# Tokens sorted by expert on the chip, and the experts' matmuls run over 15 tiles of 128 slots

### Which function is being tuned?

```python
xn = layernorm(x)                                    # [8, 512, 128]
q, k, val = heads(xn * gamma + beta)                 # Wq, Wk, Wv and biases
AC = einsum('bihd,bjhd->bhij', q + u, k)
BD = relative_shift(einsum('bihd,jhd->bhij', q + v, pe @ Wpos))
attn = softmax((AC + BD) / sqrt(128)) @ val
probs = softmax(xn @ Wr); top_probs, top_idx = top_k(probs, 2)
cw = zeros(n, 8).at[rows, top_idx].add(top_probs / top_probs.sum())
for e in range(8):
    x1, x3 = split(xn @ W13[e])                      # W13: [8, 128, 688]
    ffn = ffn + cw[:, e:e+1] * ((silu(x1) * x3) @ W2[e])   # W2: [8, 344, 128]
out = x + attn @ Wf + bf + ffn
```

### What was edited?

A token's slots are counted on TensorE (a product of the picks with a triangle of ones) and planned on VectorE. GpSimd writes each token's row, already split in two halves, to the two slots that it has in device memory (`xs`) with indirect DMAs; slots are sorted by expert, and each expert's begin at a multiple of 128, so that 15 tiles of 128 always suffice. The experts' weights are split by ScalarE and GpSimd in the first steps and all written back to device memory (`ws`); each tile then fetches the weights of the expert that owns it by an indirect DMA. The jobs are 12 (four batches of up to four tiles, three blocks of F), the down projections 8. Their results go to device memory (`ys`), are gathered back by token, weighed by ScalarE and added by GpSimd. The routing itself computes the same picks and weights.

```diff
-    JOBS = E * FT
+    TILES = TOPK * T + E - 1
+    BATCHES = -(-TILES // T)
+    JOBS = BATCHES * FT
+    EW = 2 * F + FT * D
...
-    JOB_AT = (0, 3, 5, 8, 11, 14, 17, 19, 21, 22, 24, 27, 28, 30, 33, 35, 37, 38, 40, 43, 46, 49, 52, 55)
-    DOWN_AT = (12, 14, 18, 20, 25, 27, 31, 34, 37, 40, 42, 44, 50, 52, 59, 61)
+    JOB_AT = (21, 22, 24, 27, 28, 30, 37, 38, 40, 43, 46, 47)
...
-    WARM_AT = {10: 14}
     LAST = UNITS + 1
-    W13_AT = {2: 1, 9: 2, 18: 3, 22: 4, 29: 5, 35: 6, 43: 7}
-    W2_AT = {5: 0, 13: 1, 20: 2, 26: 3, 32: 4, 38: 5, 45: 6, 53: 7}
+    SPLIT_AT = {0: 1, 1: 2, 2: 3, 4: 4, 5: 5, 7: 6, 9: 7}
+    PREFIX_AT = 8
+    PLAN_AT = (9, 10, 11)
+    SCATTER_AT = {11: (0, 1, 2, 3), 12: (4, 5, 6, 7)}
+    FETCH_AT = {13: (0, 1), 14: (2, 3), 17: (4, 5), 18: (6, 7), 29: (8, 9), 30: (10, 11), 35: (12,), 36: (13,), 37: (14,)}
+    XS_AT = {19: 0, 25: 1, 35: 2, 41: 3}
+    GATHER_AT = {54: (0, 1, 2, 3), 55: (4, 5, 6, 7)}
+    WEIGH_AT = 56
...
+        ws = nc.dram_tensor("ws", [E * P, 2 * EW], F16).ap()
+        xs = nc.dram_tensor("xs", [TILES * P, 2 * D], F16).ap()
+        ys = nc.dram_tensor("ys", [TILES * P, D], F32).ap()
...
+        ring = sb("ring", [P, WSLOTS, 2 * EW], F16)
+        stage = ring[:, WR:WSLOTS, :].bitcast(F32)
+        xrow = sb("xrow", [P, T, 2 * D], F16)
         hb = sb("hb", [P, HB, S])
         x3c = sb("x3c", [P, S])
...
+        def down_tiles(b, half):
+            for t in range(half * T // 2, min((half + 1) * T // 2, in_batch(b))):
                 yield t, y_ps[:, t * D:(t + 1) * D]
...
-                if e >= WST:
-                    sp.wait_ge(s["w13_lo"], e - WST + 1)
-                    sp.wait_ge(s["w2_lo"], 2 * (e - WST + 1))
-                sp.dma_start(wstage[:, e % WST, :], W13[e]).then_inc(s_w[e], 16)
-                sp.dma_start(w2stage[:, e % WST, 0:FT - 1, :],
+                g = e % WR
+                if e >= WR:
+                    sp.wait_ge(s["split_lo"], e - WR + 1)
+                sp.dma_start(stage[:, g, 0:2 * F], W13[e]).then_inc(s_w[e], 16)
+                sp.dma_start(stage[:, g, 2 * F:2 * F + (FT - 1) * D].rearrange("p (f d) -> p f d", d=D),
                              W2[e, 0:(FT - 1) * P, :].rearrange("(f p) d -> p f d", p=P)).then_inc(s_w[e], 16)
-                sp.dma_start(w2stage[0:FW[-1], e % WST, FT - 1, :], W2[e, (FT - 1) * P:F, :]).then_inc(s_w[e], 16)
+                if e < WR:
+                    sp.wait_ge(s["stage_set"], 1)
+                sp.dma_start(stage[0:FW[-1], g, 2 * F + (FT - 1) * D:EW], W2[e, (FT - 1) * P:F, :]).then_inc(s_w[e], 16)
+
...
+            def write_expert(e):
+                sp.wait_ge(s["split_lo"], e + 1)
+                sp.dma_start(ws[e * P:(e + 1) * P, :], ring[:, e % WR, :]).then_inc(s_ws[e % WR], 16)
+
+            def read_slots(b):
+                n = in_batch(b)
+                if b == 0:
+                    sp.wait_ge(s["scattered"], 16 * TOPK * T)
+                else:
+                    sp.wait_ge(s["xs_mm"], b)
+                sp.dma_start(xrow[:, 0:n, :], xs[b * T * P:(b * T + n) * P, :].rearrange("(i p) c -> p i c", p=P)
+                             ).then_inc(s["rows_in_slots"], 16)
+
+            def write_results(b):
+                n = in_batch(b)
+                sp.wait_ge(s["y_scaled"], 2 * b + 2)
+                sp.dma_start(ys[b * T * P:(b * T + n) * P, :].rearrange("(i p) d -> p i d", p=P),
+                             ysb[:, 0:n, :]).then_inc(s["y_written"], 16)
 
...
-            sp.dma_start(order_bc[:, :], order.partition_broadcast(P)).then_inc(s["order_in"], 16)
-            for e in range(1, WST):
+            sp.dma_start(plan[:, :], order.partition_broadcast(P)).then_inc(s["order_in"], 16)
+            for e in range(1, WR):
                 load_expert(e)
             sp.dma_start(wf_sb[:, :], wf).then_inc(s["wf_in"], 16)
-
+            sp.wait_ge(s["zeros_set"], 1)
+            sp.dma_start(xs.rearrange("(p r) c -> p r c", p=P),
+                         zeros[:, 0:2 * D].unsqueeze(1).broadcast_to([P, TILES, 2 * D])).then_inc(s["slots_zeroed"], 16)
+
+            write_expert(0)
+            load_expert(4)
             write_scores(0)
+            write_expert(1)
+            load_expert(5)
+            write_expert(2)
+            load_expert(6)
+            write_expert(3)
+            load_expert(7)
             read_scores(0)
+            write_expert(4)
             write_scores(1)
+            write_expert(5)
             read_scores(1)
+            write_expert(6)
             write_scores(2)
-            load_expert(3)
+            write_expert(7)
             read_scores(2)
-            load_expert(4)
+            read_slots(0)
             write_scores(3)
             read_scores(3)
-            load_expert(5)
+            read_slots(1)
             write_scores(4)
             read_scores(4)
-            load_expert(6)
+            read_slots(2)
+            write_results(0)
             write_scores(5)
             read_scores(5)
-            load_expert(7)
+            write_results(1)
+            read_slots(3)
...
                                    ALU.subtract).then_inc(s["wpt_made"], 1)
 
-            def split_w13(e):
-                r = e % WR
...
+            def split_x():
+                pool.wait_ge(s["norm1"], 1)
+                rows = xrow[:, :, :].rearrange("p t (a d) -> p a t d", a=2)
+                pool.tensor_scalar(rows[:, 0], xn1[:, :, :], 1.0, 1.0, ALU.mult, ALU.mult).then_inc(s["xrow_hi"], 1)
+                pool.wait_ge(s["xrow_hi"], 1)
+                pool.tensor_tensor(rows[:, 1], xn1[:, :, :], rows[:, 0], ALU.subtract).then_inc(s["xrow_lo"], 1)
...
+            def split_low(e):
+                ge(pool, "split_hi", e + 1)
+                pool.tensor_tensor(ring[:, e % WR, EW:2 * EW], stage[:, e % WR, :], ring[:, e % WR, 0:EW],
+                                   ALU.subtract).then_inc(s["split_lo"], 1)
+
+            def scatter(i):
+                if i == 0:
+                    pool.wait_ge(s["planned"], 9)
+                    pool.wait_ge(s["slots_zeroed"], 16)
+                    pool.wait_ge(s["xrow_lo"], 1)
+                pool.indirect_dma_start(xs, bass.IndirectOffsetOnAxis(ap=slot_i[:, i:i + 1], axis=0),
+                                        xrow[:, i % T, :], None).then_inc(s["scattered"], 16)
+
+            def fetch(j):
+                if j == 0:
+                    pool.wait_ge(s["planned"], 14)
+                    for r in range(WR):
+                        pool.wait_ge(s_ws[r], 16 * (E // WR))
+                if j >= WSLOTS:
+                    b, i = divmod(j - WSLOTS, T)
+                    pool.wait_ge(s["down_mm"], 2 * b + i // 2 + 1)
+                pool.indirect_dma_start(ring[:, j % WSLOTS, :], None, ws,
+                                        bass.IndirectOffsetOnAxis(ap=owner_i[:, j:j + 1], axis=0)
+                                        ).then_inc(s_tile[j % WSLOTS], 16)
+
+            def gather(i):
+                if i == 0:
+                    pool.wait_ge(s["y_written"], 16 * BATCHES)
+                    pool.wait_ge(s["hidden_lo"], JOBS)
+                pool.indirect_dma_start(yg[:, i, :], None, ys,
+                                        bass.IndirectOffsetOnAxis(ap=slot_i[:, i:i + 1], axis=0)).then_inc(s["y_in"], 16)
+
+            def add_experts():
+                total = acc[:, :, :].rearrange("p t d -> p (t d)")
+                for k in range(TOPK):
+                    ge(pool, "y_weighed", T * (k + 1))
+                    ge(pool, "y_added", k)
+                    pool.tensor_tensor(total, total, yg[:, k * T:(k + 1) * T, :].rearrange("p t d -> p (t d)"),
+                                       ALU.add).then_inc(s["y_added"], 1)
 
             def turn_sum(p):
                 ge(pool, "angle_cos", p + 1)
@@ -387,21 +488,21 @@
                                    ALU.subtract).then_inc(s["angle_lo"], 1)
 
             def split_hidden(j):
...
-            def scale_expert(e, half):
-                ge(act, "down_mm", 2 * e + half + 1)
-                ge(act, "y_added", 2 * (e - 1) + half + 1)
-                if e == 0 and half == 0:
-                    act.wait_ge(s["cw_made"], 1)
-                for t, y in down_tiles(e, half):
-                    i = t % (T // 2)
-                    ins = act.activation(ysb[:, half, i * D:(i + 1) * D], y, ACT.Copy, scale=cw[:, t, e:e + 1])
-                ins.then_inc(s["y_scaled"], 1)
...
+                if b == 0:
+                    act.wait_ge(s["lg_mm"], 1)
+                ge(act, "linear_mm", FT * b)
+                act.activation(xnT[:, :, 0:n], y_ps[:, :].bitcast(F16).rearrange("p (a s) -> p a s", a=2)[:, :, 0:n],
+                               ACT.Copy).then_inc(s["xs_made"], 1)
+
+            def evac_results(b, half):
+                ge(act, "down_mm", 2 * b + half + 1)
+                if half == 0:
+                    ge(act, "y_written", 16 * b)
```

(159 more changed lines are left out.)

207 lines of the change are left out of this document (109 added, 98 removed).

### What did one profiled run look like?

The page is one execution under the profiler, slowest core; times in us unless marked ns, Lnnn a source line. Parts: engine busy times, 40 slices in busy tenths (PEclk is TensorE's granted clock), DMA queues, the critical chain, the costliest instruction groups (busy, mean ns, idle before and its releaser), DMA issues.

```text
span 202.8 us, 5163 instructions; the slowest of 8 cores (196.5 to 202.8 us)
## 1 busy us (share of the span) xinstructions
PE 181.0 (89%) x1824; PEld 121.9 (60%) x1824; DVE 154.9 (76%) x332; ACT 140.5 (69%) x262; POOL 127.2 (63%) x174
## 2 busy tenths in 40 slices
PE   7597898999797999998969999999899899998893
PEld 2243446665664667664656586765577577766782
DVE  0738987999969378958976977878968877789661
ACT  2664474899577665887659866867769756589761
POOL 8276038386737381989895985979796846355200
PEclk9969999999998799999999999999999999999998
DMA  5975015392796592507253517053204260000001
GB/s 134 252 205 204 0 83 130 102 286 32 132 251 138 115 319 91 208 1 268 45 208 107 207 42 272 3 209 94 116 5 164 45 208 2 3 2 0 3 3 52
DMA packets 8320, 24.05 MB, mean 119 GB/s; under 512 B 1192, under 2 KB 4456, under 8 KB 6248
## 3 DMA queue, kind: packets, MB, share of 16 engines
q1 hardware_dynamic: 8008, 23.45, 38.9%
q10 hardware_dynamic: 288, 0.28, 0.6%
HBM read 15.06 MB, written 8.67 MB: 117 GB/s over the span
## 4 chain that ended last, share of the span: by engine, by line
PE 43%; POOL 16%; DVE 13%; DMA 12%; issue 9%; ACT 5%; DVEq 0%; POOLq 0%; ACTq 0%
PE bank L757 7%; PE bank L715 6%; DMA scratch<-bdw 6%; PE bank L700 5%; PE bank L769 5%; PE bank L686 4%; DMA bdr<-scratch 4%; POOL hl L404 2%; DMA acc<-x 2%; PE bank L671 2%; PE bank L738 2%; POOL hh L401 2%; PE bank L674 2%; POOL xn L382 2%; PE bank L627 2%
## 5 line engine op out<-in xcount | busy, mean ns | idle before, releaser
L533 ACT ACTIVATE bdr<-bdr,nmax 128x512 f32<-128x512 f32 x64 | 46.3, 723 | 15.8 <-DVE nmax L987 15.1
L994 DVE TENSOR_TENSOR PTl<-bank,PTh 128x512 f16<-128x512 f32 x64 | 43.7, 685 | 1.5 <-ACT PTh L538 1.2
L538 ACT ACTIVATE PTh<-bank 128x512 f16<-128x512 f32 x64 | 37.7, 591 | 7.2 <-PE bank L715 6.8
L715 PE MATMUL bank<-tab,bdr 128*128 128x128 f32 x256 | 38.9, 275 | 0.6 <-ACT bdr L533 0.5
L757 PE MATMUL bank<-xnT,w 128*128 128x512 f16 (+1 forms) x144 | 36.4, 390 | 1.6 <-DVE placed L949 1.3
L715 PEld LDWEIGHTS bank<-tab,bdr 128*128 128x128 f32 x256 | 29.1, 140 | 10.3 <-issue 5.1
L987 DVE CUSTOM_DVE_ANT_0 bdr<-bank,placed 128x512 f32<-128x512 f32 x32 | 22.1, 691 | 14.3 <-PE bank L700 13.5
L686 PE MATMUL bank<-slot_k,slot_qu 32*128 32x512 f16 x64 | 24.6, 384 | 6.1 <-DVE nmax L987 4.9
L404 POOL TENSOR_TENSOR hl<-hb,hh 128x512 f16<-128x512 f32 (+1 forms) x24 | 27.8, 1159 | 2.0
L401 POOL TENSOR_SCALAR hh<-hb 128x512 f16<-128x512 f32 (+1 forms) x24 | 14.8, 616 | 19.6 <-DVE hb L1030 18.7
L987 DVE CUSTOM_DVE_ANT_0 bdr<-bank,bdr 128x512 f32<-128x512 f32 x32 | 21.9, 685 | 6.0 <-PE bank L686 4.3
(11 more groups left out here) (141 smaller groups left out, 346.5 us busy)
## 6 DMA issues: line engine op xcount, KB each, us to landing
scratch<-bdw SPq DMA_DIRECT2D x8, 1026.0 KB, 8.3
bdr<-scratch SPq DMA_DIRECT2D x8, 1024.0 KB, 5.4
wstage<-W SPq DMA_DIRECT2D x8, 344.0 KB
w2stage<-W SPq DMA_DIRECT2D x8, 128.0 KB
trig_sb<-trig SPq DMA_DIRECT2D x1, 640.0 KB, 9.7
enc<-encoded SPq DMA_DIRECT2D x1, 513.0 KB, 10.6
w2stage<-W SPq DMA_DIRECT2D x8, 44.0 KB
tab<-table SPq DMA_DIRECT2D x1, 320.0 KB, 7.1
```

The costliest lines, as they stand in the source:

```text
L533: act.activation(e, e, ACT.Exp, bias=nmax[:, k % GU:k % GU + 1], scale=-1.0).then_inc(s["exp_done"], 1)
L538: act.activation(PTh[:, k % PTR, :], turned_bank(k)[:, :], ACT.Copy).then_inc(s["hi_made"], 1)
L715: mm = pe.transpose(turned_bank(k)[:, c * P:(c + 1) * P], scores_of(k)[:, c * P:(c + 1) * P], idf)
L994: V.tensor_tensor(PTl[:, k % PTR, :], turned_bank(k)[:, :], PTh[:, k % PTR, :], ALU.subtract).then_inc(s["lo_made"], 1)
```

### What were the times without the change?

| | |
|---|---|
| three timed runs | 205.0, 205.75, 215.8 us; median 205.75 |
| the profiled execution | 204.59 us; its slowest core has a span of 202.8 us |
| spans of the eight cores | 196.5 to 202.8 us |
| busy in the span: TensorE, VectorE, ScalarE, GpSimd | 181.0, 154.9, 140.5, 127.2 us |
| moved by DMA | 24.05 MB, 119 GB/s over the span |
| expert jobs, down projections | 24 of 512 tokens, 16 of 256 tokens |

### What happened to the run time?

The changed kernel takes 237.28 us (median of 4 runs, 235.97 to 239.75), beside 205.38 us before: 1.158 times as long, with a 95% interval of 1.146 to 1.170. In the profiled execution the slowest core has a span of 236.0 us instead of 202.8.

What follows compares the result with a forecast made beforehand. The prediction took the fullest engine of each stretch to set the pace. From 205.75 us it took 13 gained in steps freed of jobs and added 7.5 given back: about 200 us, range 188 to 213.

Steps and rivals of the forecast that it cites:

- TensorE's work falls by about 25 us: Loop, busiest engine: matmuls fall to 23 us plus some 3 us for transposes and counting, 25 us less, little on the path.
- Steps 10 to 20 and 52 to 63, freed of jobs, fall to VectorE's pace and gain 13 us: Loop steps losing their jobs: about 2.1 us a step instead of 2.75, 13 us gained over 23 steps.
- Steps 0 to 9 gain nothing, and the early DMA costs 3 us: Early loop: ScalarE receives 10 us of splits; some 8 MB of DMA take 31 us against 27, about 3 us of stall.
- VectorE's first product waits for GpSimd's split of the rows, 1.5 us: VectorE's first product: waiting for GpSimd to split the rows gives back 1.5 us.
- The gathers at the end cost 3 us: Step 56: ScalarE waits for eight gathers issued one after another behind the last result's write, about 3 us.
- The way to slower that was named: ScalarE waits for late weights in steps 4 to 9, position scores arrive late, gathers hold the last steps 8 us: 213 us.

### Why was the prediction wrong?

The forecast was 200 us, in a range of 188 to 213, with 0.46 for faster. It was 237.3. The main cause is that sorting sends data through device memory, and engines that work in order stand behind its transfers: out and back for the weights and the rows, out and back for the results (40.7 MB moved instead of 24.1). With seven of the eight experts' write-backs left out the kernel took 229.3 us; with the weighing of the results moved behind the last exponentials as well, 228.6 us, and 205 to 215 on the cores of one die; with the indirect DMAs replaced by plain ones on top of that, 218.0. Before the change it was 205. So some 19 of the 32 us are told apart by runs, and the last 13 are not. They lie unevenly: in the profiled execution of that last kernel its quickest core took 201.9 us, where cores before the change took 196.5 to 202.8, and three of its slower cores took 6 to 9 us more than that one for units 24 to 28, in which TensorE waited 5 to 9 us for a read of sorted rows. (A unit is one head's block of 128 query tokens; its time is taken between the starts of two exponentials.)

**TensorE's work falls by about 25 us.** Held as work, and without worth. The 270 gate and linear matmuls were busy 17.7 us where 36.4 were, and the down matmuls 16.4 where 35.0 were. But TensorE's busy time is 181.0 us in both kernels: it waited, the granted clock fell to 0.64 at 40 to 90 us, and other matmuls took longer (the transposes 47.6 us instead of 38.9, the score products 28.3 instead of 24.6).

**Steps 10 to 20 and 52 to 63, freed of jobs, fall to VectorE's pace and gain 13 us.** This step failed, and it carried the forecast's sign. Units 8 to 20 took 35.4 to 38.0 us before on the eight cores, and 44.9 to 49.1 after. That was not only the traffic: with the seven write-backs left out, the weighing moved and the indirect DMAs made plain they took 34.5 to 37.3 us, as long as before. The busy time of the fullest engine was taken as the pace, and both halves of that were off. VectorE's busy time was not the 2.1 us a unit of the forecast: on the quickest core of that last kernel it was 30.1 us for the 12 units, 2.5 a unit, against 30.8 before. And the stretch took 37.2 us on that core, not 30.1, since a unit passes through a chain that also holds score reads, the rotation of the next head (VectorE, GpSimd, ScalarE, GpSimd, TensorE) and the placing of diagonals. TensorE was busy 30.3 us in it, at a clock of 0.68, where it was busy 33.1 and 34.6 us on two cores before, at 1.00 and 0.96. So it had gaps before and has more of them now; that the jobs had been filling them is the reading that fits, and no run tests it further or shows which link of the chain sets its pace. Of the late steps units 52 to 63 gained: 18.5 us instead of 21.1 where the weighing was moved behind them. The working had a slip of its own too: 23 steps at 2.75 less 2.1 us are 15 us, not 13.

**Steps 0 to 9 gain nothing, and the early DMA costs 3 us.** The mechanism was right and the size was far off: units 0 to 8 took 31.6 us instead of 20.4, so 11.2 and not 3. The forecast compared bytes (8 MB) with a full rate (260 GB/s). Both were near: 9.6 MB moved between 15 and 56.2 us, when unit 8 began, at 233 GB/s and a DMA share of 0.89. But a transfer behind that queue lands late as a whole: the first score write took 14.4 us and its read 12.0, against 8.6 and 7.0 before, and unit 8 needs that read. With only one expert written back, the read landed 7 to 9 us sooner on six of the eight cores and units 4 to 8 took 11.0 us instead of 17.3. Units 0 to 4 took some 3 us more than before in every one of these kernels (13.8 to 15.3 us instead of 11.3), also without the write-backs; no run takes that apart.

**VectorE's first product waits for GpSimd's split of the rows, 1.5 us.** It hardly did: VectorE waited 0.8 and 1.0 us for it on two cores and not at all on six.

**What the sum did not have: GpSimd waits for the write-back, and with it the next head.** The last write of split weights, issued at 66.2 us, landed at 85.5. GpSimd stood at the first fetch for 9.0 us, and behind it in its program stood the rotation of the next head, for which TensorE then waited 6.7 us. With one expert written back units 12 to 16 took 10.1 us instead of 15.7 on a core without the late signals told of below. With the fetches of the full kernel moved three steps later the same units took 9.3 to 9.7 us on one die, but then TensorE waited for the tiles' weights and the kernel took 239.3 us: this move did not take the wait away, it only paid it elsewhere.

By the Trainium skill, DMA: Bandwidth & Descriptors, section Anatomy of one DMA — SWDGE (gpsimd) path, a DMA costs a fixed 2.0 us or so and its bytes at 436 GB/s; an estimate from that for a fetch of 536 KB is 3.3 us. The trace disagrees by far, and the measurement decides: the fetches landed after 9.8 to 18.0 us (median 15.9), the first eight of them issued within 11 us of each other and in a stretch in which the DMA engines were 96% busy (90 to 115 us).

**The gathers at the end cost 3 us.** Mis-sized: units 56 to 60 took 16.0 us instead of 5.8, so they cost 10.2. Each of the eight is issued 1.25 us after the last, 10 us in all, the last lands 2.5 us after it is issued, and the weighing takes 2.4 us, all ahead of the next exponential on ScalarE. The forecast set the steps of the loop against the burst and forgot that the loop runs faster there than its 2.75 us a unit: 1.5 us in units 56 to 60 and 2.0 in units 60 to 63 before the change. With the weighing seven steps later units 56 to 60 took 5.3 us on a core without the late signals told of below.

**The way to slower that was named** had the late score reads, the late loads and the gathers, and gave 213 us. Two of its three mechanisms were there: late score reads, though behind the write-backs in the DMA queues and not behind ScalarE, which waited only 2.9 us for weights, and the gathers, at 8 us near the 10.2 measured. It had far too little for the early stretch.

**A cost found only by taking the others away.** With the seven write-backs left out and the weighing moved, the cores of one die still took 213.6 to 226.1 us. VectorE stood idle there for up to 6.1 us at a time within bursts of indirect DMAs on GpSimd or just behind them, and what it waited for was TensorE: the semaphore of a score product recorded as done at 67.8 us was raised at 73.85. On these four cores TensorE's semaphores were raised up to 8.0 us after the recorded end of the matmul, on the four others within 0.05 us, with the same program and the same bursts. With those DMAs plain and issued by SyncE, and the same bytes, they came within 0.05 us on all cores, no core had such a wait, and the median fell from 228.6 to 218.0. In the changed kernel itself these waits of VectorE's additions are 4.4 to 14.1 us on cores 4 to 7 and none on the others, and yet its dies are alike (medians of 232.3 and 232.8 us), so they lie largely under the other waits. How a burst delays TensorE, or its signals, is open; and no run with indirect DMAs is on record for the chip on which the kernel with plain ones ran.

The Trainium skill, SBUF — State Buffer, section SBUF: two separate sides, tells of an exclusive lock between VectorE and GpSimd for operations with two inputs in SBUF or in a two-port mode. The trace does not bear it out as the cause here: VectorE was waiting for TensorE, its operation reads one input from PSUM, and the cores of the other die ran the same program without late signals.

### What carries over to other kernels?

Halving an engine's work can gain nothing where that work was filling gaps in a chain through several engines: price the chain without the work, unit by unit, before counting the work as time. A detour through device memory must be priced from issue to landing under the load that it makes itself, and then every wait on it must be followed into the in-order program of its engine, to what stands behind it. And a wait for gathered data belongs behind the last work that doesn't need it.

### What did the runs show of the hardware?

- An indirect DMA of 128 rows took GpSimd 0.96 to 0.99 us on average, whether its rows had 512 or 4,288 bytes, and the next one began 0.3 us later: 31 of them are 39 us of GpSimd.
- Around bursts of them TensorE's semaphores were raised up to 8.0 us after the recorded end of the matmul, and VectorE and ScalarE waited for them, VectorE up to 6.1 us at a time (kernel of 228.6 us). In all seven profiled kernels with indirect DMAs VectorE's additions had such waits on the cores of one die alone. On one chip it was the same die in every run: in all five runs of that kernel cores 4 to 7 were the longer ones, by 10 to 18 us. In the two kernels without indirect DMAs TensorE's semaphores came within 0.05 us.
- Raising the granted clock from 0.64 to 0.91 with filler matmuls, in a stretch in which TensorE waited for others, changed the time by +1.3 us, the cost of the fillers included.
- On core 4 of the changed kernel the scaled add of the slot plan, a VectorE operation on 128x32 elements with both inputs in SBUF, started at 64.16 us and took 2.09 us, where its neighbours of that size took 0.2: GpSimd's split of two SBUF operands ran from 63.99 us for 2.22 us, and both ended within 0.05 us. The Trainium skill, SBUF — State Buffer, section SBUF: two separate sides, says that such a pair is served one at a time, whole instruction by whole instruction; the trace agrees.
